# Another order for the prologue and the first chunk of a recurrent block with a quantised FFN

## The chip, the cores and the metric

One Trainium2 chip, one core. The metric is the device time of one execution in microseconds (us). A change of 0.5% is 1.6 us here.

## The reference

Two gated residual layers over x of shape (32, 128, 256), with a context of the same shape. The first is a recurrent "cross attention", the second a feed-forward layer with ternary weights:

```python
# first layer: a scan over the 128 steps of the sequence, on layernorm(x) as q and ctx as k and v
r = decay * r + kt * vt
retained = (qt * r).reshape(B, D)
inp = retained @ Wi.T + bi
gate = sigmoid(inp @ Wg.T + bg)
blended = gate * state + (1.0 - gate) * inp
state = tanh(blended @ A.T + inp @ Bm.T)
out = state @ Wo.T + bo
# second layer
Wq = clip(round(W / (mean(abs(W)) + eps)), -1, 1)          # for W1 and W2
h = relu(layernorm(x) @ Wq1.T + b1);  out = h @ Wq2.T + b2
# both: x = x + tanh(g) * out
```

Only `state` makes a true chain from step to step; all else can be done for many steps at once.

## The kernel before

**Tiling.** The 128 steps are cut into 16 chunks of 8 steps. A chunk has 8 x 32 = 256 columns, and the 256 features lie as two halves of 128 partitions. Nearly every tile of a chunk is therefore 128 x 512. Products keep float accuracy by a split of both factors into a high and a low part: ScalarE writes the high part (`ret_hi`, `inp_hi`, `rest_hi`, `s_hi`, `h_hi`), VectorE the low part (`ret_lo` and so on, L648 to L732), and TensorE adds up high x high, low x high and high x low.

**Pipeline.** A chunk passes through five stages in five successive bodies: `norm` (loads, layer norm), `project` (decay scan `scan` L633, `retain` L642, `inp_product`, `inp_out` L413, `gate_product`, `gate_out` L422, `rest_all` L658, `rest_high`, `rest_low`, `from_inp`, `from_rest`), `chain` (the 8 steps of the recurrence), `attend` (`state_high` L442, `state_low` L691, output product, residual, second norm) and `ffn`. Body c works on chunk c+2, c+1, c, c-1 and c-2 in these stages.

**A step.** For step j, `gated_state` on VectorE waits for the tanh of the step before and writes `m_hi` (L681), `m_all` and `m_lo` (L686). `step` on TensorE multiplies them by A (L1071, L1077), and `tanh_step` on ScalarE (L467) gives the state. The rest of a body is laid between these by hand, in slots j = 0 to 7. There is no scheduler: each engine runs its instructions in the order of its own program, and an instruction that waits on a semaphore holds up all that is behind it on its engine. `prep(...)` on VectorE also waits for the end of its own instruction.

**The prologue** does norm and project of chunk 0 and prepares the weights: `wi` and `wg` in two parts (`whole_low`, L798), maxima of A, Wo and b1 (`mx`, L825 to L829), a transpose and a small product on TensorE that spread the maxima over the partitions (L1193, L1195), powers of two and scales (L835 to L846), and from these `bm`, `aw`, `a`, `wo` in two scaled parts (`scaled_high` L482, `scaled_low` L791).

**`first()`** is body 0, the chain of chunk 0. It also projects chunk 1, takes the mean of |W1| and |W2| (`half_sum` L477, `sums_of_partition`, a product, `threshold`) and begins the ternary weights: a quarter of W1 or W2 is quantised by `side_sign` on ScalarE (L488) and `ternary` on VectorE (L883). There are eight such pairs, placed by the tables `SIGN_AT` and `TERNARY_AT` as (body, slot). Body 2 is the first that has all five stages; it is the first to use them, in its slots 0 to 6. `gates_of_columns` forms the gated bias rows `b2_g` and `bo_g` (L863, L864), which two DMAs of GpSimd add to `x_res` and `x1` (L364, L356).

`keep_warm(n)` issues n matmuls on zeros into a bank that is not in use.

Of the kernel before, what the change touches and what calls it, by code (L numbers as in the profile page):

```python
# [18 lines left out]
def build(nc, x_in, ctx_in, wsq_in, w1_in, w2_in, cols_in, rows_in, out):  # L19
# [33 lines left out]
    with ctx:  # L53
# [93 lines left out]
        act_prep = sem("act_prep")  # L147
        pe_prep = sem("pe_prep")
# [72 lines left out]
        SIGN_AT = {(0, 3): 0, (0, 5): 2, (0, 7): 1, (1, 0): 3, (1, 2): 4, (1, 4): 5, (1, 6): 6, (1, 7): 7}  # L221
        TERNARY_AT = {(0, 4): 0, (0, 6): 2, (1, 1): 1, (1, 3): 3, (1, 5): 4, (2, 0): 5, (2, 1): 6, (2, 3): 7}
# [18 lines left out]
        def step_cols(j):  # L241
# [359 lines left out]
        def _(dve):  # L601
# [745 lines left out]
```

## Time and profile before

| | us |
|---|---|
| median of 3 runs | 320.89 (319.73 to 321.32) |
| profiled execution, its own time | 319.58 |
| its span, first to last instruction | 317.4 |
| TensorE busy in the span | 304.0 (96%) |
| VectorE busy | 283.4 (89%) |
| ScalarE busy | 236.9 (75%) |
| GpSimd busy | 78.5 (25%) |
| first tanh of chunk 0 | starts at 21.15 |
| last tanh of chunk 0 | starts at 35.02 |
| first tanh of chunk 1 | starts at 38.64 |
| first tanh of chunk 2 | starts at 56.19 |

The profiled execution is one execution; the 2.2 us between its time and its span lie ahead of the first and behind the last recorded instruction. A tanh (L467) ends a step of the recurrence, so its start times are the marks along the kernel.

### The profile page before, as it was taken

The numbers are of one execution on the slowest core, as the hardware profiler recorded it, in microseconds if no ns is written. First come the engines' busy times: TensorE is split into PE (matmuls) and PEld (weight loads), VectorE is DVE, ScalarE is ACT, GpSimd is POOL, SyncE is SP. The second block draws the span as 40 slices with busy tenths as digits, with TensorE's granted clock in tenths as the row PEclk, the third lists the DMA queues.
The fourth block names the chain that finished last, engine by engine and source line by source line (L and its number), as shares of the span: only waits on it lengthen the run. The fifth ranks groups of instructions, "written<-read, shape, count | busy, mean of one in ns | idle before, by whom it ended". The sixth has DMA issues, their size and how long they took to land. (4 is left out here: it accounts for less than half of the span.)

```text
span 317.4 us, 10191 instructions
## 1 busy us (share of the span) xinstructions
PE 304.0 (96%) x3818; PEld 278.1 (88%) x3818; DVE 283.4 (89%) x816; ACT 236.9 (75%) x556; POOL 78.5 (25%) x138
## 2 busy tenths in 40 slices
PE   7889979999999999999999999999999999999995
PEld 5767868899999999999999999999999999997784
DVE  5889899999999999999999999999999998968763
ACT  4585548787778787887877787878877777857693
POOL 2021133241231323141412313231414121141230
PEclk9999999999999999999999999999999999999999
DMA  7903405123444435251533434441514314171321
GB/s 283 404 11 101 100 35 82 58 49 50 134 69 136 66 118 84 71 113 33 134 45 132 66 132 66 127 71 59 126 32 135 45 66 66 69 101 36 68 33 66
DMA packets 19399, 29.16 MB, mean 92 GB/s; under 512 B 1840, under 2 KB 10288, under 8 KB 19120
## 3 DMA queue, kind: packets, MB, share of 16 engines
q0 software_dynamic: 8720, 8.39, 18.5%
q1 hardware_dynamic: 10224, 19.93, 17.9%
q10 hardware_dynamic: 432, 0.53, 0.5%
q8 instruction: 15, 0.25, 0.3%
q14 instruction: 8, 0.07, 0.1%
HBM read 16.26 MB, written 4.19 MB: 64 GB/s over the span
## 5 line engine op out<-in xcount | busy, mean ns | idle before, releaser
L467 ACT ACTIVATE state<-pre_ps,sc 128x64 f32<-128x64 f32 x128 | 40.0, 312 | 51.2 <-PE pre_ps L1077 51.0
L457 ACT ACTIVATE hid<-hid_ps,b_s 128x256 f32<-128x256 f32 x120 | 50.2, 470 | 11.4 <-PE hid_ps L1116 9.7
L1116 PE MATMUL hid_ps<-xt_lo,w_q 128*128 128x256 f16 x240 | 55.5, 272 | 0.0
L1128 PE MATMUL y_ps<-w_q,h_lo 128*128 128x256 bf16 x240 | 55.5, 272 | 0.0
L1116 PE MATMUL hid_ps<-xt_hi,w_q 128*128 128x256 f16 x240 | 55.5, 272 | 0.0
L1128 PE MATMUL y_ps<-w_q,h_hi 128*128 128x256 bf16 x240 | 55.5, 272 | 0.0
L1071 PE MATMUL pre_ps<-m_hi,a_hi 128*128 128x32 f16 x508 | 42.6, 179 | 4.5 <-DVE m_hi L681 4.3
L732 DVE TENSOR_TENSOR h_lo<-hid,h_hi 128x512 f16<-128x512 f32 x60 | 41.3, 688 | 3.1 <-ACT h_hi L463 1.4
L1071 PEld LDWEIGHTS pre_ps<-m_hi,a_hi 128*128 128x128 f16 x508 | 33.7, 96 | 10.7 <-DVE m_hi L681 6.5
L1071 PE MATMUL pre_ps<-m_hi,a_lo 128*128 128x32 f16 x508 | 41.5, 177 | 0.0
L463 ACT CAST h_hi<-hid 128x512 f16<-128x512 f32 x60 | 37.1, 619 | 1.9
L1077 PE MATMUL pre_ps<-m_lo,a_hi 128*128 128x32 f16 x508 | 32.4, 178 | 0.3
L681 DVE SCALAR_TENSOR_TENSOR m_hi<-state,gate 128x64 f16<-128x64 f32 x127 | 27.0, 212 | 6.4 <-ACT state L467 6.1
L686 DVE TENSOR_TENSOR m_lo<-m_all,m_hi 128x64 f16<-128x64 f32 x127 | 28.6, 225 | 4.3
L1071 PEld LDWEIGHTS pre_ps<-m_hi,a_lo 128*128 128x128 f16 x508 | 31.7, 96 | 0.6
L683 DVE SCALAR_TENSOR_TENSOR m_all<-state,gate 128x64 f32<-128x64 f32 x127 | 27.8, 219 | 0.0
L356 POOL DMA_DIRECT2D x<-b_g x15 | 18.5, 1231 | 36.4 <-DVE xh L719 36.4
L318 POOL TENSOR_TENSOR ve<-mv,eps 128x2 f32<-128x2 f32 x16 | 4.5, 281 | 88.4 <-DVE mv L616 88.4
L364 POOL DMA_DIRECT2D x_res<-bo_g x15 | 25.0, 1665 | 3.6 <-DVE bo_g L864 3.6
L1128 PEld LDWEIGHTS y_ps<-w_q,h_lo 128*128 128x128 f16 x240 | 23.3, 97 | 2.3
L350 POOL TENSOR_TENSOR ve<-mv,eps 128x2 f32<-128x2 f32 x15 | 3.6, 242 | 87.6 <-DVE mv L713 87.5
L1128 PEld LDWEIGHTS y_ps<-w_q,h_hi 128*128 128x128 f16 x240 | 23.2, 97 | 2.4
(181 smaller groups left out, 916.5 us busy)
## 6 DMA issues: line engine op xcount, KB each, us to landing
x_norm<-x_in SPq DMA_DIRECT2D x16, 256.0 KB, 2.7
cx<-ctx_in SPq DMA_DIRECT2D x16, 256.0 KB, 3.1
x_res<-x_in SPq DMA_DIRECT2D x16, 256.0 KB, 3.3
x_res<-bo_g POOLq DMA_DIRECT2D x16, 256.0 KB, 4.8
x<-b_g POOLq DMA_DIRECT2D x15, 256.0 KB, 3.9
y_out<-y SPq DMA_DIRECT2D x15, 256.0 KB, 2.0
w_raw<-w_in SPq DMA_DIRECT2D x2, 1024.0 KB, 8.4
wsq<-wsq_in SPq DMA_DIRECT2D x3, 256.0 KB, 5.1
```

What stands on the lines that cost most here:

```text
L364: pool.dma_start(x_res[:, chain[1] % 2, :, :], bo_g[:, :].unsqueeze(1).to_broadcast([P, TILES, D]), accum_op=ALU.add).then_inc(bo_added[ch ...
L457: last = nc.scalar.activation(hid[:, p % 2, u, :], hid_ps[p % 2][:, u * N:(u + 1) * N], ACT.Relu, bias=b1_s[:, 2 * p + u:2 * p + u + 1], s ...
L463: nc.scalar.copy(h_hi[:, 2 * p:2 * p + 2, :], hid[:, p % 2, :, :]).then_inc(h_hi_set, 1)
L467: nc.scalar.activation(state[:, q[1] % 2, :, step_cols(j)], pre_ps[q[1] % 2][:, :].rearrange("p (k n) -> p k n", k=K)[:, :, step_cols(j)], ...
L681: nc.vector.scalar_tensor_tensor(out=m_hi[:, :, :], in0=before, scalar=STATE_SCALE, in1=now, op0=ALU.mult, op1=ALU.mult).then_inc(m_hi_set, 1)
L683: nc.vector.scalar_tensor_tensor(out=m_all[:, :, :], in0=before, scalar=STATE_SCALE, in1=now, op0=ALU.mult, op1=ALU.mult).then_inc(m_all_s ...
L686: nc.vector.tensor_tensor(m_lo[:, :, :], m_all[:, :, :], m_hi[:, :, :], ALU.subtract).then_inc(m_lo_set, 1)
L732: nc.vector.tensor_tensor(h_lo[:, 2 * p:2 * p + 2, :], hid[:, p % 2, :, :], h_hi[:, 2 * p:2 * p + 2, :], ALU.subtract).then_inc(h_lo_set, 1)
L1071: nc.tensor.matmul(pre_ps[q[1] % 2][:, m * N + j * B:m * N + (j + 1) * B], w[:, k, m * P:(m + 1) * P], m_hi[:, k, :], start=False, stop=Fa ...
L1077: last = nc.tensor.matmul(pre_ps[q[1] % 2][:, m * N + j * B:m * N + (j + 1) * B], a_hi[:, k, m * P:(m + 1) * P], m_lo[:, k, :], start=Fals ...
L1116: last = nc.tensor.matmul(hid_ps[p % 2][:, u * N:(u + 1) * N], w1_q[:, k, cut], v[:, par, k, :], start=n == 0, stop=n == len(terms) - 1)
L1128: last = nc.tensor.matmul(y_ps[:, t * D:(t + 1) * D], h[:, f, t * P:(t + 1) * P], w2_q[:, f, :], start=f == 0 and t == 0 and h is h_hi, st ...
```

## The change

- `whole_low` for `wi` and `wg` moves from VectorE to GpSimd, behind `xh1_set` of chunk 0; TensorE waits for `pool_prep` there.
- VectorE: two of the maxima come ahead of `ret_low`; the first norm statistics of chunk 1 stand in the wait for the scales; `S_CH` is computed ahead of `inp_low` and the other scales behind `bm_lo` and `aw_lo`; `a_lo` comes ahead of `rest_low` and the scan of chunk 1.
- ScalarE: `bm_hi` and `aw_hi` come ahead of `gate_out`; `half_sum` 1 to 3 move into `first()`; the normalisation of chunk 1 (`norm_apply`) moves from VectorE to ScalarE, with its shift from GpSimd; `inp_out`, `gate_out` of chunk 1 stand one step earlier.
- ScalarE takes over `b2_g` and `bo_g`, behind the last tanh of chunk 0, followed by `side_sign(0)` and `side_sign(2)`, which before lay in slots 3 and 5.
- VectorE: no `ternary` in `first()` any more; the two that were there make the later ones move on by one or two places (last one: slot 4 of body 2), and `wo_lo`, the sums and the threshold move to slot 6.
- TensorE: fewer idle matmuls (65 to 61 ahead of `first()`, 48 to 18 in it), `from_inp` of chunk 1 whole ahead of step 7.
- SP: W1 is loaded in two halves with the loads of chunk 1 between them.

The core of the diff:

```diff
-        SIGN_AT = {(0, 3): 0, (0, 5): 2, (0, 7): 1, (1, 0): 3, (1, 2): 4, (1, 4): 5, (1, 6): 6, (1, 7): 7}
-        TERNARY_AT = {(0, 4): 0, (0, 6): 2, (1, 1): 1, (1, 3): 3, (1, 5): 4, (2, 0): 5, (2, 1): 6, (2, 3): 7}
+        SIGN_AT = {(0, 6): 0, (0, 7): 2, (1, 0): 1, (1, 2): 3, (1, 4): 4, (1, 6): 5, (1, 7): 6, (2, 1): 7}
+        TERNARY_AT = {(1, 0): 0, (1, 1): 2, (1, 3): 1, (1, 5): 3, (2, 0): 4, (2, 1): 5, (2, 3): 6, (2, 4): 7}
...
+            # GpSimd
+            def whole_low(name, high, part, weight):
+                pool.wait_ge(act_prep, adone[name])
+                nc.gpsimd.tensor_tensor(part[:, :, :], wsq[weight][:, :, :], high[:, :, :].bitcast(f32),
+                                        ALU.subtract).then_inc(pool_prep, 1)
             rstd1_of((0, 0))
-            rstd1_of((0, 1))
+            pool.wait_ge(xh1_set, 1)
+            whole_low("wi", wi_hi, wi_lo, WI)
+            whole_low("wg", wg_hi, wg_lo, WG)
+            rstd1_of(NEXT_CHUNK)
+            shift1_of(NEXT_CHUNK)
...
             # ScalarE, prologue
             half_sum(0)
             inp_out((0, 0))
-            half_sum(1)
-            act.wait_ge(dve_prep, done["sc"])
+            act.wait_ge(dve_prep, done["s_ch"])
             scaled_high(bm_hi, BM, S_CH)
+            scaled_high(aw_hi, WA, S_CH)
             gate_out((0, 0))
-            scaled_high(aw_hi, WA, S_CH)
+            act.wait_ge(dve_prep, done["s_a"])
+            scaled_high(a_hi, WA, S_A)
             rest_high((0, 0))
-            scaled_high(a_hi, WA, S_A)
             carry((0, 0))
             square((0, 1))
-            half_sum(2)
...
             # ScalarE, first()
                 tanh_step(CHUNK, 0)
-                half_sum(3).then_inc(act_prep, 1)
+                norm_apply(NEXT_CHUNK)
                 tanh_step(CHUNK, 1)
-                scaled_high(wo_hi, WO, S_WO)
+                half_sum(1)
                 tanh_step(CHUNK, 2)
                 ret_high(NEXT_CHUNK)
+                act.wait_ge(dve_prep, done["sc"])
+                scaled_high(wo_hi, WO, S_WO)
                 tanh_step(CHUNK, 3)
-                side_sign(0)
+                half_sum(2)
+                inp_out(NEXT_CHUNK)
                 tanh_step(CHUNK, 4)
-                inp_out(NEXT_CHUNK)
                 tanh_step(CHUNK, 5)
-                side_sign(2)
+                half_sum(3).then_inc(act_prep, 1)
+                gate_out(NEXT_CHUNK)
                 tanh_step(CHUNK, 6)
-                gate_out(NEXT_CHUNK)
+                rest_high(NEXT_CHUNK)
                 tanh_step(CHUNK, 7)
-                rest_high(NEXT_CHUNK)
                 carry(NEXT_CHUNK)
                 square(THIRD)
-                side_sign(1)
+                act.wait_ge(act_prep, adone["gates"])
+                act.wait_ge(rows_in_s, 16)
+                nc.scalar.mul(b2_g[:, :], rows[:, 1, :], gates[:, 1:2])
+                nc.scalar.mul(bo_g[:, :], rows[:, 0, :], gates[:, 0:1]).then_inc(act_prep, 1)
+                side_sign(0)
+                side_sign(2)
...
             # VectorE, prologue, from the maxima on (new order)
             mx of b1, mx of A; ret_low; mx of Wo; mx_t; mx_d; norm_stats(NEXT_CHUNK); top; bound; pow2; inv; S_CH
             inp_low; norm_mean(NEXT_CHUNK); bm_lo; aw_lo; S_A, I_CH, S_WO, S_X, S_H; rest_all; a_lo; rest_low
             scan(NEXT_CHUNK)
...
             # VectorE, first()
                 gated_state(CHUNK, 1)
-                norm_apply(NEXT_CHUNK)
-                sums_of_partition()
                 gated_state(CHUNK, 2)
                 retain(NEXT_CHUNK)
                 gated_state(CHUNK, 3)
                 ret_low(NEXT_CHUNK)
-                threshold()
-                scaled_low("wo", wo_hi, wo_lo, WO, S_WO)
                 gated_state(CHUNK, 4)
                 norm_stats(THIRD)
                 norm_mean(THIRD)
-                ternary(0)
                 gated_state(CHUNK, 5)
                 inp_low(NEXT_CHUNK)
                 gated_state(CHUNK, 6)
+                scaled_low("wo", wo_hi, wo_lo, WO, S_WO)
+                sums_of_partition()
                 norm_apply(THIRD)
-                ternary(2)
-                gates_of_columns()
-                gated_state(CHUNK, 7)
                 rest_all(NEXT_CHUNK)
+                threshold()
+                gated_state(CHUNK, 7)
                 rest_low(NEXT_CHUNK)
+                gates_of_columns()
...
             # TensorE, first() (new order)
             step 1; normed_t(NEXT_CHUNK); keep_warm(4); step 2; keep_warm(6); step 3; inp_product(NEXT_CHUNK)
             step 4; keep_warm(8); step 5; gate_product(NEXT_CHUNK); step 6; the product of the sums; from_inp(NEXT_CHUNK, 0)
             from_inp(NEXT_CHUNK, 1); step 7; from_rest(NEXT_CHUNK)
```

## Rows read from the trace of the kernel before

**Rows 1.** Busy time by engine in three stretches, with granted clock and DMA

```profile
core 0: us, PE busy (x) PEld busy (x) DVE busy (x) ACT busy (x) POOL busy (x), PEclk, DMA share, GB/s
...
21.15:36.00 14.85, 12.89 (x168) 11.04 (x167) 13.40 (x47) 8.74 (x21) 2.68 (x3) 1.00 0.17 55
36.00:54.87 18.87, 17.16 (x210) 14.86 (x208) 17.34 (x49) 12.12 (x29) 4.98 (x8) 1.00 0.42 85
...
82.00:250.00 168.00, 168.00 (x2196) 157.91 (x2195) 159.00 (x464) 133.48 (x317) 45.00 (x76) 1.00 0.40 92
```

**Rows 2.** Timeline (start, duration, engine, line): hand-over from chunk 0 to chunk 1

```profile
35.02 0.32 ACT L467 ACTIVATE state<-pre_ps,sc 128x64 f32<-128x64 f32 x1 [0.77 <-PE pre_ps L1077]
...
36.03 0.63 ACT L398 ACTIVATE cx<-cx 128x512 f32<-128x512 f32 x1
...
36.56 0.70 ACT L488 ACTIVATE side<-w_raw,thr 128x512 bf16<-128x512 f32 x1
...
37.17 0.62 ACT L442 ACTIVATE s_hi<-state 128x512 f16<-128x512 f32 x1
...
37.82 0.69 DVE L691 SCALAR_TENSOR_TENSOR s_lo<-state,s_hi 128x512 f16<-128x512 f32 x1 [0.65 <-ACT s_hi L442]
...
38.43 1.35 DVE L633 TENSOR_TENSOR_SCAN r<-keep,cx 128x576 f32<-128x576 f32 x1
...
39.70 0.20 DVE L681 SCALAR_TENSOR_TENSOR m_hi<-state,gate 128x64 f16<-128x64 f32 x1
```

**Rows 3.** Timeline of the prologue, VectorE, ScalarE and TensorE

```profile
9.94 0.69 DVE L648 TENSOR_TENSOR ret_lo<-ret,ret_hi 128x512 fp32r<-128x512 f32 x1 [0.15 <-ACT ret_hi L408]
...
11.22 0.68 DVE L829 TENSOR_REDUCE mx<-wsq 128x1 f32<-128x512 f32 x1
...
15.45 0.14 DVE L846 TENSOR_SCALAR sc<-inv 128x1 f32<-128x1 f32 x1
...
16.25 0.82 ACT L422 ACTIVATE gate<-ret_ps,cols 128x256 f32<-128x256 f32 x2
...
19.46 0.37 PE L1027 MATMUL pre_ps<-rest_hi,aw_hi 128*128 128x256 f32 x1
...
21.15 0.31 ACT L467 ACTIVATE state<-pre_ps,sc 128x64 f32<-128x64 f32 x1
```

**Rows 4.** Timeline: GpSimd beside VectorE, and its largest arithmetic instruction

```profile
1.89 0.29 POOL L312 TENSOR_SCALAR_AFFINE_SELECT ident<-ident 128x128 f32<-128x128 f32 x1 [0.25 <-POOL state L310]
...
16.58 0.72 DVE L791 SCALAR_TENSOR_TENSOR bm_lo<-wsq,sc,bm_hi 128x512 fp32r<-128x512 f32 x1
...
16.74 0.61 POOL L318 TENSOR_TENSOR ve<-mv,eps 128x2 f32<-128x2 f32 x1 [10.44 <-DVE mv L616]
```

**Rows 5.** Timeline of chunk 0: first state of VectorE, a short step, the projection of chunk 1

```profile
22.10 0.23 DVE L681 SCALAR_TENSOR_TENSOR m_hi<-state,gate 128x64 f16<-128x64 f32 x1
...
24.12 1.08 DVE L642 TENSOR_TENSOR ret<-ret_ps,r 128x512 f32<-128x512 f32 x1
...
25.06 0.31 ACT L467 ACTIVATE state<-pre_ps,sc 128x64 f32<-128x64 f32 x1 [1.06 <-PE pre_ps L1077]
...
26.39 0.32 ACT L467 ACTIVATE state<-pre_ps,sc 128x64 f32<-128x64 f32 x1 [0.51 <-PE pre_ps L1077]
...
26.77 0.36 PE L1027 MATMUL inp_ps<-ret_hi,wi_hi 128*128 128x256 f32 x1
...
27.80 0.63 PE L1036 MATMUL inp_ps<-ret_lo,wi_hi 128*128 128x256 f32 x4
```

**Rows 6.** Timeline: a ternary piece in chunk 1; state and product of step 5 of chunk 2

```profile
41.19 0.74 DVE L883 SCALAR_TENSOR_TENSOR w_q<-w_raw,thr,side 128x512 bf16<-128x512 f32 x1
...
66.90 0.22 DVE L681 SCALAR_TENSOR_TENSOR m_hi<-state,gate 128x64 f16<-128x64 f32 x1
...
68.11 0.19 PE L1071 MATMUL pre_ps<-m_hi,a_hi 128*128 128x32 f16 x1
```

**Rows 7.** TensorE at the kernel's end: stretch, busy, granted clock, DMA share, GB/s

```profile
312.50:314.50 2.00, 1.27 (x12) 1.00 0.19 66
314.50:315.75 1.25, 0.10 (x1) 1.00 0.00 0
...
316.00:316.50 0.50, 0.00 (x0) 0.50 0.73 252
```

More of the change, by code:

```diff
@@ L245, in build @@
         QUARTERS = 4
-        PREP = ["zero", "keep", "wi_lo", "mx", "wg_lo", "mx_t", "mx_d", "bound", "top", "inv", "s_a", "sc", "bm_lo", "aw_lo",
-                "a_lo", "gpart", "gmean", "thr", "wo_lo", "ternary0", "ternary2", "gates_out"]
-        PREP += [f"ternary{n}" for slot, n in TERNARY_AT.items() if slot > (0, 6)]
+        PREP = ["zero", "keep", "mx", "mx_t", "mx_d", "bound", "top", "inv", "s_ch", "bm_lo", "aw_lo", "s_a", "sc",
+                "a_lo", "wo_lo", "gpart", "gmean", "thr", "gates_out"]
+        PREP += [f"ternary{n}" for n in TERNARY_AT.values()]
         done = {name: n + 1 for n, name in enumerate(PREP)}
-        APREP = ["gates", "wi", "wg", "bm", "aw", "a", "sums", "wo"]
+        APREP = ["gates", "wi", "wg", "bm", "aw", "a", "wo", "sums", "bo_b2"]
+        PPREP = ["wi_lo", "wg_lo"]
+        pdone = {name: n + 1 for n, name in enumerate(PPREP)}
         APREP += [f"side{n}" for n in SIGN_AT.values()]
@@ L827, in _ @@
             nc.vector.tensor_reduce(mx[:, 0:1], wsq[WA][:, :, :], AX.XY, ALU.max, apply_absolute_value=True)
+            ret_low((0, 0))
             dve.wait_ge(wsq_in_s[WO], 16)
             prep("mx", nc.vector.tensor_reduce(mx[:, 1:2], wsq[WO][:, :, :], AX.XY, ALU.max, apply_absolute_value=True))
-            whole_low("wg", wg_hi, wg_lo, WG)
             dve.wait_ge(pe_prep, 1)
@@ L840, in _ @@
             prep("inv", nc.vector.reciprocal(inv[:, :], pow2[:, :]))
+            prep("s_ch", nc.vector.tensor_scalar(S_CH, inv[:, 0:1], WEIGHT_TOP * STATE_SCALE, None, ALU.mult))
+            inp_low((0, 0))
+            norm_mean(NEXT_CHUNK)
+            scaled_low("bm", bm_hi, bm_lo, BM, S_CH)
+            scaled_low("aw", aw_hi, aw_lo, WA, S_CH)
             prep("s_a", nc.vector.tensor_scalar(S_A, inv[:, 0:1], WEIGHT_TOP, None, ALU.mult))
-            nc.vector.tensor_scalar(S_CH, inv[:, 0:1], WEIGHT_TOP * STATE_SCALE, None, ALU.mult)
             nc.vector.tensor_scalar(I_CH, pow2[:, 0:1], 1.0 / (WEIGHT_TOP * STATE_SCALE), None, ALU.mult)
@@ L846, in _ @@
             prep("sc", nc.vector.tensor_scalar(S_H, inv[:, 2:3], HIDDEN_TOP, None, ALU.mult))
-            norm_stats((0, 1))
-            norm_mean((0, 1))
-            scaled_low("bm", bm_hi, bm_lo, BM, S_CH)
             rest_all((0, 0))
-            scaled_low("aw", aw_hi, aw_lo, WA, S_CH)
+            scaled_low("a", a_hi, a_lo, WA, S_A)
             rest_low((0, 0))
-            scan((0, 1))
-            scaled_low("a", a_hi, a_lo, WA, S_A)
+            scan(NEXT_CHUNK)
             def gates_of_columns():
@@ L860, in gates_of_columns @@
                 nc.vector.tensor_scalar(gate_sc[:, 1:2], pow2[:, 2:3], 1.0 / HIDDEN_TOP, gates[:, 1:2], ALU.mult, ALU.mult)
-                nc.vector.tensor_scalar(b1_s[:, :], cols[:, C_B1:C_B1 + F], S_H, None, ALU.mult)
-                dve.wait_ge(rows_in_s, 16)
-                nc.vector.tensor_scalar(b2_g[:, :], rows[:, 1, :], gates[:, 1:2], None, ALU.mult)
-                prep("gates_out", nc.vector.tensor_scalar(bo_g[:, :], rows[:, 0, :], gates[:, 0:1], None, ALU.mult))
+                prep("gates_out", nc.vector.tensor_scalar(b1_s[:, :], cols[:, C_B1:C_B1 + F], S_H, None, ALU.mult))
             def sums_of_partition():
@@ L1188, in _ @@
             keep_warm(WARM["ret"])
-            pe.wait_ge(dve_prep, done["wi_lo"])
+            pe.wait_ge(pool_prep, pdone["wi_lo"])
             inp_product((0, 0))
@@ L1196, in _ @@
             keep_warm(WARM["top"])
+            pe.wait_ge(pool_prep, pdone["wg_lo"])
             gate_product((0, 0))
@@ L1210, in first @@
                 normed_t(NEXT_CHUNK)
+                keep_warm(4)
+                step(CHUNK, 2)
                 keep_warm(WARM_STEP)
-                step(CHUNK, 2)
+                step(CHUNK, 3)
+                inp_product(NEXT_CHUNK)
+                step(CHUNK, 4)
+                keep_warm(8)
+                step(CHUNK, 5)
+                gate_product(NEXT_CHUNK)
+                step(CHUNK, 6)
                 pe.wait_ge(dve_prep, done["gpart"])
                 nc.tensor.matmul(y_ps[:, 0:2], ones[:, :], gpart[:, :], start=True, stop=True).then_inc(pe_prep, 1)
-                keep_warm(WARM_STEP)
-                step(CHUNK, 3)
-                keep_warm(WARM_STEP)
-                inp_product(NEXT_CHUNK)
-                step(CHUNK, 4)
-                keep_warm(WARM_STEP)
-                step(CHUNK, 5)
-                keep_warm(WARM_STEP)
-                gate_product(NEXT_CHUNK)
-                step(CHUNK, 6)
                 from_inp(NEXT_CHUNK, 0)
-                keep_warm(2)
+                from_inp(NEXT_CHUNK, 1)
                 step(CHUNK, 7)
-                from_inp(NEXT_CHUNK, 1)
-                keep_warm(WARM["first_rest"])
                 from_rest(NEXT_CHUNK)
```

30 lines of the change are left out of this document (13 added, 17 removed).

## Prediction, made before the changed kernel ran

> **What bounds the kernel now.** I read the busy time by stretch first, then the start times of the tanh instructions (L467), then the timeline. From 82 to 250 us TensorE is busy for all of 168 us at a granted clock of 1.00 [rows 1]. There the reader is to see that nothing is to be gained behind the first chunks: the change leaves the steady bodies alone, so it can only move the moment at which they begin. From 21.15 to 36.00 and on to 54.87 TensorE is busy 87% and 91%, VectorE 90% and 92% [rows 1]: chunk 0 and chunk 1 are chains, not a full engine.
>
> The question is then which chain hands chunk 0 over to chunk 1. The timeline of 35 to 40 us tells it: last tanh of chunk 0 at 35.02, then on ScalarE square (36.03), a sign (36.56), `s_hi` (37.17); then on VectorE `s_lo` (37.82), the scan of chunk 2 (38.43), and only then the `m_hi` of chunk 1's step 1 (39.70) [rows 2]. That is 4.68 us behind the last tanh, with each instruction starting as the one before it ends. The first tanh of chunk 1 (38.64) is not in this chain. What the change makes of chunk 1 must be read from that `m_hi`.
>
> **Prologue, up to the first tanh (21.15 before).** In my counts a step from one instruction to the next dependent one is its duration plus 0.04, and back to back on one engine its duration less 0.1.
>
> `whole_low` leaves VectorE: twice 0.69, as for `ret_low`, the same form [rows 3]. The first was hidden under `ret_hi`, and a reduction fills its place; the second leaves the path of the maxima. On GpSimd the trace has no such instruction. Its largest is the select over 128 elements, 0.29 [rows 4]. Bounds: below, VectorE's 0.69; above, 0.1 for the start, then (0.29 - 0.1) x 4 for 512 elements, doubled for the second operand: 1.6. I take 1.25, nearer to the upper end, since that row is GpSimd's own.
>
> A second cost: GpSimd and VectorE stand in each other's way. `ve`, a 128x2 instruction, starts at 16.74 and takes 0.61, to 17.35, just behind the end of `bm_lo` (16.58 + 0.72 = 17.30) [rows 4]; both read two SBUF tiles. So `wi_lo` starts when the half scan ends (about 7.95), `wi_lo` ends at 9.2, `wg_lo` at 10.45. TensorE wants `wi_lo` only at 9.9. `ret_low`, ready to go at 9.86 (9.94 before [rows 3]), waits until 10.4 and ends at 11.1; `inp_product` ends 0.1 later than before.
> The Trainium skill, "SBUF — State Buffer", section "SBUF: two separate sides", says that the pair of ports these two share is locked for a whole instruction and the loser waits; the row of `ve` agrees. Its "GPSIMD Engine Reference", section "Elementwise — side-by-side cycle accounting", has 2.6 cycles per element for this operation, an estimate of 1.1 us plus dispatch for 512 elements; the sum by it is the same within 0.1.
>
> Maxima: the Wo reduction ends 11.7 (11.90 before: 11.22 + 0.68 [rows 3]). Without `wg_lo` in between, the transposed maximum, the spread and the powers follow by 12.1, 12.7 and 13.7; the norm statistics of chunk 1 (0.75) stand in that wait and cost 0.3 of it. `S_CH` is there at 14.2. Before, ScalarE waited for the last scale, 15.45 + 0.14 = 15.59 [rows 3]: 1.4 us sooner. But `bm_hi`, `aw_hi` were not all that counted: `inp_low` now stands behind `S_CH` (14.25 to 14.95), and `gate_product` ends at 15.6 instead of 16.2, so `gate_out` starts at 15.65 (16.25 [rows 3]). Then VectorE has `bm_lo`, `aw_lo` (which waits for `aw_hi`, 15.6) and five scales, and reaches `rest_all` at 17.15 (17.33 before): most of the gain is queued away here. `a_lo` fits into the wait for `rest_hi`. `from_rest` starts at 18.55 (19.46 before, where six idle matmuls and the wait behind them held it [rows 3]) and takes 1.7. First tanh: 20.3, so **0.9 sooner**. The split W1 load costs SP's queue one more issue; only W2 and the bias rows are behind it, and nobody waits for them here; chunk 1's x comes sooner.
>
> **Chunk 0 (13.87 us from first to last tanh before).** A step with nothing in its way takes 26.39 - 25.06 = 1.33 [rows 5]. The seven intervals now, each by what ends last:
> - 1.33: step 1. Before, the scan and `a_lo` held its `m_hi` until 22.10 [rows 5], where it could have started at 21.5; both are now done by 20.65.
> - 1.45: the transposes (0.50) and 4 idle matmuls (0.43) behind the ScalarE normalisation stand ahead of step 2.
> - 1.67: `retain` (1.08 [rows 5]) delays `m_hi` a little; then ScalarE has `ret_hi` and `wo_hi` (0.62 and 0.72) ahead of tanh 3.
> - 2.74: `inp_product` takes 27.80 + 0.63 - 26.77 = 1.66 [rows 5], then the two `inp` activations (0.82 by the gate's row [rows 3]) and `inp_hi` (0.62) stand ahead of tanh 4, which is ready 1.1 us earlier. This is a stall that the order itself makes.
> - 1.33: step 5.
> - 2.22: `gate_product` (1.66) waits for `inp_low`, then `gate_out` (0.82) stands ahead of tanh 6.
> - 2.29: `rest_all` waits for the gate, the threshold's two small instructions follow, and only then `m_hi` of step 7.
>
> Sum 13.03, last tanh at 33.3: 1.7 sooner than 35.02. From there TensorE's `from_rest` could give chunk 1's first tanh at 34.9, against 38.64 before. That is what the new order is good for, if the chain of [rows 2] lets it.
>
> **The hand-over.** ScalarE now has behind the last tanh: carry (0.2 each for it and the tanh), square 0.53 (36.03 to 36.56 [rows 2]), `b2_g` and `bo_g`, two signs at 0.61 each (36.56 to 37.17 [rows 2]), and then `s_hi`. For the two bias rows no row has the form: the gate's two activations of the same shape take 0.82 [rows 3], VectorE's two took 0.6; 0.82 is taken. Sum 0.4 + 0.53 + 0.82 + 1.22 = 2.97, against 37.17 - 35.02 = 2.15 before. `s_hi` starts at 36.3. VectorE has nothing else to do until then: `s_lo` 0.65 later, scan 0.61, then `ternary(0)`, which was in chunk 0 and is now in slot 0 of body 1, 1.27 later, and `m_hi` another 0.66 (0.74 less overlap [rows 6]). `m_hi` of step 1: 36.3 + 0.65 + 0.61 + 1.27 + 0.66 = 39.5, against 39.70 [rows 2]. Of 1.7 us won, **0.8 goes to ScalarE's queue and 0.66 to the ternary piece: 0.2 us is left.** POOL's DMA of the bias rows waits for `bo_g` (35.2) and has until 43 to land.
>
> Slots 1 to 7 of body 1 carry the same signs and ternaries as before, so they shift with it. Body 2 has one ternary more (slot 4) and one sign more (slot 1). The ternary moves `m_hi` of step 5 from 66.90 by 0.66; TensorE takes it up at 68.11 [rows 6], so it is covered; without that cover it costs 0.66. The sign delays a tanh that VectorE takes up 0.5 later. I put both at 0.05. The fewer idle matmuls are worth nothing where TensorE waits anyway.
>
> **Sum:** 319.58 - 0.2 + 0.05 = 319.4 for the profiled execution. It lay 1.3 below the median of the runs shown; by the median the forecast is 320.7.
>
> **Rivals.**
> 1. *The lead carries through.* If `s_hi`, scan and ternary did not decide, the steady state would begin with the first tanh of chunk 1: 34.9 against 38.64, -3.7, so 317.2. Half of it (319) if the stalls in slots 4, 6 and 7 are shorter than counted or chunk 1 catches up. For it: TensorE and the projection are truly ready then. Against: [rows 2] show the other chain. 0.25 for faster by over 1.6 us.
> 2. *The granted clock falls.* By my count TensorE does one step and four transposes after 34.9, then waits for `s_lo` until 37.6, works 1.1 us, and waits again until 39.7: about 1.5 us of work in 5. Before, it was filled (87% [rows 1]). At the kernel's end the granted clock went from 1.00 to 0.50 (2.4 to 1.2 GHz) at 316.0, after 1.37 us of busy records in 3.25 [rows 7]. In this place the clock has to fall before about 41 to matter: then each matmul takes twice as long; the 1.1 us between steps 1 and 2 becomes 2.2 and the 1.66 of `inp_product` becomes 3.3 in a chain that has 0.4 us of room: +0.5 to +2.5. With the -0.15 that is 321 to 323. The other side of the forecast; over 1.6 us with chance 0.17.
> 3. *GpSimd is slow.* The subtraction decides from about 1.2 us on, by `ret_low`. At 1.6 `wg_lo` ends at 11.2 and all behind it shifts by 0.7: 321.4. It takes 2.2 us or more to be 1.6 slower. At 0.69 nothing waits: 320.3. Chance 0.05 of slower.
>
> **How the numbers follow.** No change beyond 0.5% (1.6 us, about what a measurement of this kernel can tell): the forecast with small forms of all three, 0.53. Faster 0.25, slower 0.22. The likeliest case's own range is 319.3 to 322.0. The range that holds eight in ten takes in half of the first rival and most of the second: 318.3 to 322.9.
>
> **What would show it.** Right: first tanh near 20.3, last tanh of chunk 0 near 33.3, `s_hi` behind two signs near 36.3, `m_hi` of chunk 1's step 1 near 39.5, first tanh of chunk 2 within 0.4 of 56.19, PEclk 1.00. `wi_lo` between 0.7 and 1.6 on GpSimd. Wrong: a 5 in PEclk about 40 us; a first tanh of chunk 2 before 54.6; GpSimd instructions over 2 us ahead of `ret_low`.

## The result, and the profile after

| | before | after |
|---|---|---|
| median of 20 executions each, taken together | 320.27 (319.54 to 321.95) | 318.91 (318.74 to 320.46) |
| ratio of the two, 95% interval | | 0.9966 (0.9950 to 0.9981) |
| profiled execution, its own time | 319.58 | 318.80 |
| its span | 317.4 | 316.9 |
| first tanh of chunk 0, last tanh of chunk 0 | 21.15, 35.02 | 20.02, 32.92 |
| `m_hi` of chunk 1's step 1 | 39.70 | 39.05 |
| first tanh of chunk 2 | 56.19 | 55.63 |
| last tanh of the kernel | 297.48 | 296.95 |

The changed kernel is 1.1 us faster by the ratio (0.0034 x 320.3). The interval of the ratio leaves out 1, but the gain is smaller than the 0.5% (1.6 us) from which the prediction would have spoken of a change, and the time lies inside its range of 318.3 to 322.9. Some executions of either kernel are about 1.4 us longer than the rest, and a median depends on how many of them it meets. Chunk 0 was done 2.1 us sooner, and 0.65 of it was left two steps later.

The stretches of the changed kernel, in the columns of [rows 1]:

```profile
core 0: us, PE busy (x) PEld busy (x) DVE busy (x) ACT busy (x) POOL busy (x), PEclk, DMA share, GB/s
21.15:36.00 14.85, 12.79 (x164) 10.99 (x163) 10.59 (x39) 11.98 (x29) 1.80 (x3) 1.00 0.22 70
36.00:54.87 18.87, 15.85 (x178) 13.63 (x179) 17.31 (x49) 11.28 (x27) 5.45 (x9) 0.91 0.40 76
...
82.00:250.00 168.00, 168.00 (x2197) 158.03 (x2195) 158.82 (x464) 133.47 (x317) 45.34 (x78) 1.00 0.39 91
```

The steady part is what it was in [rows 1]. In the first chunk VectorE has 2.8 us less to do (10.59 for 13.40) and ScalarE 3.2 more. In the second line the granted clock is 0.91 for 1.00, and TensorE, with fewer idle matmuls, has 178 instructions for 210.

The hand-over from chunk 0 to chunk 1, a timeline of start, duration, engine and line, to be laid beside [rows 2]:

```profile
32.92 0.32 ACT L481 ACTIVATE state<-pre_ps,sc 128x64 f32<-128x64 f32 x1 [0.63 <-PE pre_ps L1082]
...
33.33 0.63 ACT L412 ACTIVATE cx<-cx 128x512 f32<-128x512 f32 x1
33.87 0.49 ACT L565 ACTIVATE b_g<-rows,gates 128x256 f32<-128x256 f32 x1
34.27 0.50 ACT L566 ACTIVATE bo_g<-rows,gates 128x256 f32<-128x256 f32 x1
34.67 1.32 ACT L502 ACTIVATE side<-w_raw,thr 128x512 bf16<-128x512 f32 x2
35.89 0.61 ACT L456 ACTIVATE s_hi<-state 128x512 f16<-128x512 f32 x1
...
36.53 0.69 DVE L711 SCALAR_TENSOR_TENSOR s_lo<-state,s_hi 128x512 f16<-128x512 f32 x1 [2.33 <-ACT s_hi L456]
...
37.14 1.35 DVE L653 TENSOR_TENSOR_SCAN r<-keep,cx 128x576 f32<-128x576 f32 x1
...
37.37 0.27 PE L1094 MATMUL att_ps<-wo_hi,s_hi 128*128 128x256 f16 x1 [2.19 <-DVE s_lo L711]
...
38.41 0.73 DVE L891 SCALAR_TENSOR_TENSOR w_q<-w_raw,thr,side 128x512 bf16<-128x512 f32 x1
39.05 0.22 DVE L701 SCALAR_TENSOR_TENSOR m_hi<-state,gate 128x64 f16<-128x64 f32 x1
```

ScalarE runs without a gap from the last tanh to `s_hi` (35.89 - 32.92 = 2.97), while VectorE idles for 2.33 us and TensorE for 2.19. Then VectorE has `s_lo`, scan and ternary piece ahead of `m_hi` (39.05 - 35.89 = 3.16).

The prologue of the changed kernel, GpSimd's two subtractions and what stands beside and behind them, beside [rows 3]:

```profile
7.30 1.66 POOL L338 TENSOR_TENSOR wi_lo<-wsq,wi_hi 128x512 fp32r<-128x512 f32 x1 [1.06 <-DVE xh L644]
8.92 1.26 POOL L338 TENSOR_TENSOR wg_lo<-wsq,wg_hi 128x512 fp32r<-128x512 f32 x1
...
9.10 0.68 DVE L838 TENSOR_REDUCE mx<-wsq 128x1 f32<-128x512 f32 x1
9.80 0.93 DVE L668 TENSOR_TENSOR ret_lo<-ret,ret_hi 128x512 fp32r<-128x512 f32 x1
10.66 0.68 DVE L841 TENSOR_REDUCE mx<-wsq 128x1 f32<-128x512 f32 x1
...
13.81 0.15 DVE L852 TENSOR_SCALAR sc<-inv 128x1 f32<-128x1 f32 x1
...
15.52 0.84 ACT L436 ACTIVATE gate<-ret_ps,cols 128x256 f32<-128x256 f32 x2 [0.18 <-PE ret_ps L1041]
...
18.38 0.35 PE L1032 MATMUL pre_ps<-rest_hi,aw_hi 128*128 128x256 f32 x1 [0.52 <-DVE a_lo L811]
```

`wg_lo` ends at 10.18, `ret_lo` at 10.73 instead of 10.63 before: it is 0.24 longer than in [rows 3] but starts 0.14 sooner. Of that, 0.09 is the execution's own start: the first norm (`xh`) began at 6.50 here and at 6.59 in the kernel before, and every mark behind it carries the difference.

Then the clock, TensorE's from 38.87 on, by stretches in the columns above:

```profile
38.87:42.28 3.41, 2.92 (x35) 2.24 (x35) 3.34 (x10) 0.93 (x2) 0.00 (x0) 0.65 0.00 0
42.28:45.70 3.42, 3.27 (x37) 2.88 (x33) 3.32 (x14) 1.48 (x4) 1.35 (x5) 0.85 0.33 80
```

The granted clock was 0.50 (1.2 GHz) from 39.92 to 43.34, just behind TensorE's two waits for `s_lo` and `m_hi`. VectorE is busy for 3.34 us of the 3.41 from 38.87 and for 3.39 us of the 3.42 at half clock: it sets the pace, and `m_hi` of steps 2 and 3 stand 43.95 - 41.22 = 2.73 apart, as before (44.59 - 41.86).

### The profile page after: what moved, and what is told of

Same layout as the page of the kernel before. It is cut to its first block and busy times, and to the rows that moved or that the text cites. A ratio compares the mean times of both kernels' runs of the same rounds, so it can differ in the third digit from the quotient of the medians.

```text
span 316.9 us, 10128 instructions
## 1 busy us (share of the span) xinstructions
PE 302.3 (95%) x3784; PEld 276.4 (87%) x3784; DVE 280.9 (89%) x810; ACT 238.5 (75%) x560; POOL 81.9 (26%) x142
## 5 line engine op out<-in xcount | busy, mean ns | idle before, releaser
L364 POOL TENSOR_TENSOR ve<-mv,eps 128x2 f32<-128x2 f32 x15 | 3.7, 249 | 87.3 <-DVE mv L733 87.2
L1121 PEld LDWEIGHTS hid_ps<-xt_hi,w_q 128*128 128x128 bf16 x240 | 23.3, 97 | 2.2
```

Source lines behind the costliest of these rows:

```text
L1121: last = nc.tensor.matmul(hid_ps[p % 2][:, u * N:(u + 1) * N], w1_q[:, k, cut], v[:, par, k, :], start=n == 0, stop=n == len(terms) - 1)
```

## The experiments

Two theories about the path. **Held hand-over**, the prediction's: what ScalarE and VectorE do between the last tanh and `m_hi` takes the lead back. **Lead lost elsewhere**: chunks 1 and 2 take back whatever comes early, so that shortening the hand-over gives nothing. Apart from them, two on the clock: the fall to half is what cost the rest of the lead, or it is free here and dear only in other places. All are edits of the changed kernel; times of the kernel before stand beside them, of the same chip. The first norm began between 6.44 and 6.86 in the profiled executions, so that distances inside an execution compare better than its marks.

**1. State first.** ScalarE's `s_hi` and first tanh of chunk 1 ahead of the bias rows and the signs.

```diff
-                nc.scalar.mul(b2_g ...); nc.scalar.mul(bo_g ...); side_sign(0); side_sign(2)
...
                     if chain:
                         tanh_step(chain, j)
+                    if peeled == 1 and j == 0:
+                        bias_rows(); side_sign(0); side_sign(2)
```

> The changed kernel with one reorder on ScalarE: the high part of chunk 0's state and the first tanh of chunk 1 come ahead of the two bias rows and the signs 0 and 2. Theory A (the chain s_hi, s_lo, scan, ternary piece, m_hi of step 1 of chunk 1 sets the start of all later chunks): s_hi starts at 33.9 instead of 35.89, that m_hi at 37.3 instead of 39.05 (the ternary piece then waits for its sign at 36.6), and all of 1.7 us stays: span about 315.2, ratio to before about 0.991. Rival B (TensorE's later slots, or the lower granted clock, set the pace of chunk 1): m_hi comes sooner but the first tanh of chunk 2 stays near 55.6 and the span near 316.9.

Measured: 318.06 (316.96 to 318.47), before 319.65, ratio 0.9937 (0.9912 to 0.9962). Its hand-over:

```profile
33.11 0.31 ACT L481 ACTIVATE state<-pre_ps,sc 128x64 f32<-128x64 f32 x1 [0.63 <-PE pre_ps L1086]
...
34.05 0.63 ACT L456 ACTIVATE s_hi<-state 128x512 f16<-128x512 f32 x1
...
34.72 0.69 DVE L715 SCALAR_TENSOR_TENSOR s_lo<-state,s_hi 128x512 f16<-128x512 f32 x1 [0.32 <-ACT s_hi L456]
...
36.69 0.75 DVE L895 SCALAR_TENSOR_TENSOR w_q<-w_raw,thr,side 128x512 bf16<-128x512 f32 x1
37.35 0.22 DVE L705 SCALAR_TENSOR_TENSOR m_hi<-state,gate 128x64 f16<-128x64 f32 x1
```

`s_hi` is 0.94 behind the tanh instead of 2.97, `m_hi` at 37.35 instead of 39.05, the first tanh of chunk 2 at 53.85 instead of 55.63: 1.7 us, all of it kept. (Measured from its own last tanh, which was 0.19 later, `m_hi` is 1.9 sooner.) That is the held hand-over, and it rules out a later taker. The profiled execution is one of the two in which the clock held (spans of 315.1 and 315.3); the other four had a mean clock of 0.993 to 0.995 and spans of 316.1 to 316.6, which is why the median gains less.

**2. Bias rows back on VectorE**, the signs left where they are.

```diff
-                nc.scalar.mul(b2_g[:, :], rows[:, 1, :], gates[:, 1:2])
-                nc.scalar.mul(bo_g[:, :], rows[:, 0, :], gates[:, 0:1]).then_inc(act_prep, 1)
+                nc.vector.tensor_scalar(b2_g[:, :], rows[:, 1, :], gates[:, 1:2], None, ALU.mult)
+                prep("gates_out", nc.vector.tensor_scalar(bo_g[:, :], rows[:, 0, :], gates[:, 0:1], None, ALU.mult))
```

> The changed kernel with the two gated bias rows back on VectorE, ahead of chunk 1. Theory A: ScalarE's queue behind the last tanh of chunk 0 is 0.8 us shorter, VectorE has 2.3 us of idle time there, so s_hi starts at 35.1, m_hi of step 1 of chunk 1 at 38.25, span about 316.1, ratio about 0.994. Rival B (that queue does not decide): span 316.9 or a little more, ratio 0.9966.

Measured: 318.29 (317.84 to 319.47), ratio 0.9959 (0.9938 to 0.9979); `m_hi` at 38.22, 0.83 sooner, first tanh of chunk 2 at 54.72, 0.91 sooner. From its own last tanh (32.87) to `m_hi` it took 5.35 instead of 6.13. The two rows cost 0.8, as the sum had them.

**3. The wait filled**: 26 idle matmuls where TensorE waited.

```diff
+                    if peeled == 1 and j == 0:
+                        keep_warm(18)
...
-                        keep_warm(4)
+                        keep_warm(12 if j == 0 else 4)
```

> The changed kernel with 18 idle matmuls ahead of the output product and 8 more behind it in slot 0 of chunk 1's body, where TensorE waits. Theory A (VectorE sets the pace of chunk 1, so the 3.4 us at half the granted clock cost nothing): granted clock 1.00 in 36 to 55, span 316.9 within 0.15, ratio 0.9966 within 0.001. Rival C (the lower clock costs what the prediction priced): 0.5 to 2.5 us faster than the changed kernel, ratio 0.989 to 0.995.

Measured: 319.23 (318.75 to 320.31), ratio 0.9979 (0.9961 to 0.9998); the profiled execution at a clock of 0.999, span 317.0. From `m_hi` of step 1 to the `m_hi` of chunk 2's step 0 it takes 54.40 - 39.23 = 15.17, against 54.30 - 39.05 = 15.25 with the fall; the kernel before, with no fall, took the same 15.17 (54.87 - 39.70). These two marks, first filled, then in the changed kernel:

```profile
39.23 0.22 DVE L701 SCALAR_TENSOR_TENSOR m_hi<-state,gate 128x64 f16<-128x64 f32 x1
...
54.40 0.23 DVE L701 SCALAR_TENSOR_TENSOR m_hi<-state,gate 128x64 f16<-128x64 f32 x1
```

```profile
39.05 0.22 DVE L701 SCALAR_TENSOR_TENSOR m_hi<-state,gate 128x64 f16<-128x64 f32 x1
...
54.30 0.23 DVE L701 SCALAR_TENSOR_TENSOR m_hi<-state,gate 128x64 f16<-128x64 f32 x1
```

In that place the half clock costs 0.1 at most. Eight of its 12 executions had a mean clock of 0.998 or more and spans of 316.9 to 317.3; in four it still fell (0.993), and these had spans of 317.9 to 318.4, about 1 us more. None of the four was profiled; that it fell in other places there is an inference, which experiments 8, 9 and 12 bear out.

**4. The low parts back on VectorE** (`wi_lo`, `wg_lo`), in their order of before.

```diff
-            whole_low("wi", wi_hi, wi_lo, WI)      # GpSimd
-            whole_low("wg", wg_hi, wg_lo, WG)
+            whole_low("wi", ...); ret_low((0, 0)); mx of b1, A, Wo; whole_low("wg", ...); mx_t    # VectorE
```

> The changed kernel with wi_lo and wg_lo back on VectorE in their old places (wi_lo ahead of ret_low and the maxima, wg_lo behind the maxima). Theory A (wg_lo on VectorE stands in the path of the scales): ret_low ends 0.2 sooner (no GpSimd instruction ahead of it), the transposed maximum comes 0.65 later (12.4 instead of 11.78), and all behind it with it: first tanh at 20.7, span 317.5, 0.5 to 0.6 above the changed kernel. Rival (GpSimd's part costs as much by its hold on the shared tiles as it saves): first tanh at 20.0 to 20.2, span 316.9.

Measured: 319.61 (319.33 to 321.43), ratio 0.9982 (0.9962 to 1.0002). The transposed maximum comes at 12.35 instead of 11.78, `S_CH` at 14.37 instead of 13.81, the first tanh at 20.62 instead of 20.02, `m_hi` at 39.66 instead of 39.05. The start of the norm is the same (6.49 and 6.50). So the move to GpSimd is worth 0.6 us, which is nearly all the kernel gained at that `m_hi` (0.65, or 0.56 without its earlier start): there the rest of the new order cancels out.

**5. Ternary pieces one place later** (none in slot 0 of body 1, last in slot 5 of body 2).

```diff
-TERNARY_AT = {(1, 0): 0, (1, 1): 2, (1, 3): 1, (1, 5): 3, (2, 0): 4, (2, 1): 5, (2, 3): 6, (2, 4): 7}
+TERNARY_AT = {(1, 1): 0, (1, 3): 2, (1, 5): 1, (2, 0): 3, (2, 1): 4, (2, 3): 5, (2, 4): 6, (2, 5): 7}
```

> The changed kernel with the ternary pieces one place later each, so that none lies in slot 0 of chunk 1's body and four and one more in the body of chunk 2 (slots 0, 1, 3, 4, 5). Theory A: m_hi of step 1 of chunk 1 at 38.4, 0.65 sooner; chunk 2 covers the fifth piece; span about 316.25, ratio 0.9945. Rival B (chunk 2 has no room for it, or the chain is elsewhere): span 316.9 or up to 0.6 more.

Measured: 319.01 (318.56 to 320.26), ratio 0.9977 (0.9957 to 0.9996), span 316.9 as with the piece. The hand-over:

```profile
36.07 0.61 ACT L456 ACTIVATE s_hi<-state 128x512 f16<-128x512 f32 x1
...
38.59 0.20 DVE L701 SCALAR_TENSOR_TENSOR m_hi<-state,gate 128x64 f16<-128x64 f32 x1
```

By the clock `m_hi` of step 1 is 0.46 sooner, but the whole execution ran 0.18 late up to `s_hi` (36.07 for 35.89). From `s_hi` to `m_hi` it takes 2.52 instead of 3.16: the piece cost 0.64. The lead lasted to the `m_hi` of chunk 2's step 5 (66.42 for 66.97). Then, in this kernel and in the changed one:

```profile
68.19 0.74 DVE L891 SCALAR_TENSOR_TENSOR w_q<-w_raw,thr,side 128x512 bf16<-128x512 f32 x1
68.86 0.22 DVE L701 SCALAR_TENSOR_TENSOR m_hi<-state,gate 128x64 f16<-128x64 f32 x1
```

```profile
66.97 0.22 DVE L701 SCALAR_TENSOR_TENSOR m_hi<-state,gate 128x64 f16<-128x64 f32 x1
...
68.15 0.68 DVE L752 TENSOR_TENSOR h_lo<-hid,h_hi 128x512 f16<-128x512 f32 x1
68.75 0.22 DVE L701 SCALAR_TENSOR_TENSOR m_hi<-state,gate 128x64 f16<-128x64 f32 x1
```

From step 5 to step 6 it takes 2.44 instead of 1.78, so the fifth piece in body 2 cost 0.66 there and put step 6 at 68.86 instead of 68.75. The piece costs what the sum had it cost at the hand-over (0.66), but this way of moving it only moves the cost: body 2 covers four pieces and not a fifth.

**6. Both: state first, as in experiment 1, and the four pieces of body 1 in slots 1, 3, 4 and 5**, four left in body 2.

```diff
+TERNARY_AT = {(1, 1): 0, (1, 3): 2, (1, 4): 1, (1, 5): 3, (2, 0): 4, (2, 1): 5, (2, 3): 6, (2, 4): 7}
```

> State and first tanh first, as in e1_state_first, and the ternary piece of slot 0 of chunk 1's body spread so that the four pieces lie in slots 1, 3, 4 and 5. Theory A: m_hi of step 1 of chunk 1 at 36.6 (37.35 in e1); the piece in slot 4 is covered, since TensorE takes up step 5 about 1 us behind its m_hi; the one in slot 5 costs 0.3. Net 0.4 sooner than e1: span 314.7, ratio about 0.992. Rival: every piece in chunk 1 costs its 0.66 whichever the slot: span 315.1, as e1.

Measured: 316.73 (316.44 to 317.92), before 320.45, ratio 0.9887 (0.9857 to 0.9917), span 314.8. `m_hi` of step 1 at 36.67, but chunk 2's at 52.30, only 0.23 sooner than in the first experiment. What came too late:

```profile
40.42 0.75 DVE L724 SCALAR_TENSOR_TENSOR x<-att_ps,gate_sc,x_res 128x512 f32<-128x512 f32 x1 [0.38 <-DMA x_res<-bo_g]
```

Of the 0.68 us won at step 1 against the first experiment, 0.45 was gone by chunk 2, and 0.38 of it is this wait of VectorE. The transfer of the bias rows, free in the prediction's sum, is next in line as soon as ScalarE writes them behind the state.

**7. Tanh 4 ahead of `inp_out`** on ScalarE.

```diff
                 half_sum(2)
-                inp_out(NEXT_CHUNK)
                 tanh_step(CHUNK, 4)
+                inp_out(NEXT_CHUNK)
```

> The changed kernel with tanh 4 of chunk 0 ahead of inp_out of chunk 1. Theory A (the stall of tanh 4 is made by the order, but gate_product behind it gives most of it back): tanh 4 at 26.0 instead of 27.12, gate_out of chunk 1 at 29.5 instead of 29.90, last tanh of chunk 0 0.4 sooner, span 316.5. Rival D (inp_out first is what the path needs): last tanh of chunk 0 no sooner or later, span 316.9 or more.

Measured: 318.55 (318.19 to 321.37), ratio 0.9949 (0.9916 to 0.9982). Tanh 4 comes 1.55 behind tanh 3 instead of 2.63, but `inp_out` then delays `inp_high` and what waits for it. From first to last tanh chunk 0 takes 12.47 instead of 12.90: 0.43 of the 1.08 are kept.

**8. The changed kernel again**, with a profile.

> The changed kernel as it is, on the same chip as the three others, to read them against: span 316.9, ratio 0.9966.

Measured: 319.87 (318.83 to 320.44), ratio 0.9971 (0.9951 to 0.9991). This profiled execution was a longer one, span 318.3. Its half clock began at 38.87, behind the wait for `s_lo`, and lasted over both stretches:

```profile
38.87:42.28 3.41, 2.73 (x24) 1.89 (x23) 3.34 (x11) 0.93 (x2) 0.00 (x0) 0.50 0.04 6
42.28:45.70 3.42, 3.42 (x28) 3.20 (x26) 3.32 (x12) 0.92 (x2) 1.08 (x3) 0.50 0.29 78
```

`m_hi` of step 1 was 0.41 later than in the first profile (39.46; its norm had begun at 6.86, 0.36 later), chunk 2's 1.37 later (55.67). The second stretch of half clock, with `inp_product` in it from 42.7 to 45.6, cost the difference, 0.96 (from `m_hi` to `m_hi` 16.21 instead of 15.25).

**9. All together**: experiments 6 and 7, and the bias rows between tanh 6 and `rest_high` of chunk 0.

```diff
                 tanh_step(CHUNK, 6)
+                nc.scalar.mul(b2_g ...); nc.scalar.mul(bo_g ...)
                 rest_high(NEXT_CHUNK)
```

> All that the runs before point to: the changed kernel with state and first tanh of chunk 1 first, the four ternary pieces of chunk 1 in slots 1, 3, 4 and 5, tanh 4 ahead of inp_out, and the two bias rows on ScalarE between tanh 6 and rest_high, where ScalarE waits 0.7 us for VectorE. Theory A: against e6_first_slots the wait of the residual for the DMA of the bias row (0.38 us at 40.4) goes, and 0.4 us comes from tanh 4: span 314.0, ratio about 0.987. Rival: the two bias rows delay rest_high and give it back, span 314.4 to 314.8.

**10. All together, filled**: the same with 28 more idle matmuls.

```diff
-                keep_warm(8)                          # ahead of step 5, chunk 0
+                keep_warm(14)
-                        keep_warm(4)                  # body 1, each slot
+                        keep_warm((12, 6, 4, 12, 4, 4, 4, 4)[j])
-            keep_warm(WARM["mx"])
+            keep_warm(WARM["mx"] + 4)
```

> e9_all with 28 more idle matmuls where TensorE waits (behind the maxima, ahead of step 5 of chunk 0, in slots 0, 1 and 3 of chunk 1). Theory A: the granted clock decides nothing in the executions in which it stays at 1.00; the span of those is that of e9_all within 0.2. What it may change is how many executions have a mean clock of 0.995 or less: of the runs before, a third to a half, each about 1.2 us longer. Theory C (those executions come from TensorE's waits in chunk 0 and 1): fewer of them, median 0.3 to 1 us below that of e9_all. Rival: as many as before, or the idle matmuls delay steps by 0.2 to 0.5 us.

Measured: 315.83 (315.77 to 317.14), before 319.53, ratio 0.9887 (0.9868 to 0.9905) for 9; 315.84 (315.80 to 316.01), ratio 0.9881 (0.9866 to 0.9897) for 10. These are the best versions, 3.7 us below the kernel before. Without filling, four executions had spans of 313.8 to 313.9 and two, with a fall of the clock, 315.1 and 315.3; with filling all five lay from 313.9 to 314.2, and the medians are equal. The wait of experiment 6 is gone (`m_hi` of steps 2 and 3 stand 2.74 apart in 9, where 6 had 3.21). The same stretch in the profiled execution of 9 and of 10:

```profile
44.02:47.43 3.41, 3.41 (x21) 3.06 (x21) 2.78 (x8) 0.93 (x2) 0.68 (x1) 0.50 0.00 0
```

```profile
44.02:47.43 3.41, 3.41 (x47) 3.17 (x44) 3.34 (x11) 2.00 (x6) 0.62 (x2) 1.00 0.00 0
```

TensorE's busy time is equal, but it has 21 matmuls in the one and 47 in the other, and VectorE waits. `m_hi` of step 5 and of step 6, again of 9 and of 10:

```profile
44.91 0.22 DVE L702 SCALAR_TENSOR_TENSOR m_hi<-state,gate 128x64 f16<-128x64 f32 x1
...
48.15 0.23 DVE L702 SCALAR_TENSOR_TENSOR m_hi<-state,gate 128x64 f16<-128x64 f32 x1 [1.31 <-ACT state L481]
```

```profile
45.00 0.22 DVE L702 SCALAR_TENSOR_TENSOR m_hi<-state,gate 128x64 f16<-128x64 f32 x1
...
46.84 0.22 DVE L702 SCALAR_TENSOR_TENSOR m_hi<-state,gate 128x64 f16<-128x64 f32 x1
```

In this place (`gate_product`) the step takes 3.24 at half clock and 1.84 at the full one: 1.4 us.

**11. A third subtraction on GpSimd**, into a tile that nobody reads, to see how the engines share.

```diff
             whole_low("wg", wg_hi, wg_lo, WG)
+            nc.gpsimd.tensor_tensor(spare[:, :, :], wsq[WG][:, :, :], wg_hi[:, :, :].bitcast(f32), ALU.subtract)
```

> The changed kernel with a third 128x512 subtraction on GpSimd right behind wg_lo, into a tile that nobody reads, so that GpSimd is busy 1.2 us longer. In the changed kernel ret_low was issued at 9.80 and took 0.93 instead of 0.69, as wg_lo ended at 10.18. If the hold is by turns, ret_low still ends at 10.7 and the third subtraction waits for it, first tanh as before. If GpSimd keeps what it has, ret_low ends at 12.1, the maxima and inp_product shift by up to 1.3 us and the first tanh comes at 21.0 to 21.4.

Measured in one execution, with a profile: 320.4.

```profile
9.05 1.27 POOL L339 TENSOR_TENSOR wg_lo<-wsq,wg_hi 128x512 fp32r<-128x512 f32 x1
...
9.93 0.93 DVE L670 TENSOR_TENSOR ret_lo<-ret,ret_hi 128x512 fp32r<-128x512 f32 x1
...
10.28 1.73 POOL L346 TENSOR_TENSOR spare<-wsq,wg_hi 128x512 f32<-128x512 f32 x1
```

`ret_lo` is no longer than without the third one: it gets its turn when `wg_lo` ends, and the third waits for it (1.73 for 1.27). The first tanh is at 20.20 and `m_hi` of step 1 at 39.24, 0.18 and 0.19 late, of which the later start of the first norm (6.65) makes 0.15. The time of 320.4 is no effect of the added instruction's own: the half clock lay from 47.22 to 50.63, on `gate_product`, and put step 6 at 51.33 where the changed kernel, 0.19 added, has 49.88.

**12. The changed kernel, filled throughout**: 46 idle matmuls, those of 3 and 10 together (the 8 more in slot 0 counted once).

> The changed kernel with 46 more idle matmuls in TensorE's waits (18 ahead of the output product and 8 behind it in slot 0 of chunk 1, 2 and 8 in slots 1 and 3, 6 ahead of step 5 of chunk 0, 4 behind the maxima). e3_filled, with those of slot 0 alone, had a mean clock of 0.993 and 1.2 us more in 4 of 12 executions. Theory C (those come from the waits in chunk 0 and in slots 3 and 4 of chunk 1): nearly all executions at a mean clock of 0.997 or more, span 317.0 to 317.3, median 0.3 us below the changed kernel's. Rival (they come from elsewhere, or fall at random): a third of the executions at 0.993 to 0.995 as in e3_filled.

Measured: 319.11 (318.81 to 319.34), before 319.81, ratio 0.9970 (0.9956 to 0.9983). All 12 executions had a mean clock of 0.998 or more and spans of 316.9 to 317.4. Of 32 executions of the changed kernel none reached 0.997, and 12 had spans of 317.9 to 318.7. TensorE's waits in chunks 0 and 1 are thus what lets the clock fall. Filling them takes away the long executions and leaves the short ones as they were. The median gains nothing that shows: the ratio to the kernel before is that of the changed kernel as it is (0.9966 and 0.9971).

## Why the prediction held, and where it was off

- **Prologue.** Forecast 20.3 for the first tanh, measured 20.02. `S_CH` was forecast for 14.2 (13.81 + 0.15 = 13.96), `gate_out` for 15.65 (15.52), `from_rest` for 18.55 (18.38). The mis-sized term is `ret_low`. The prediction had it wait out two subtractions until 10.4 and end at 11.1; it ended at 10.73. The subtraction itself took what was expected (1.26 for 1.25), but the first ended at 8.96 for 9.2 and the second at 10.18 for 10.45, and `ret_low` was done 0.55 behind that. The start of the kernel also moves by itself: the first norm began at 6.50 and 6.86 in two executions of this same program, and the first tanh (20.02 and 20.41) with it; against the kernel before (6.59) this makes 0.09 of the gain.
- **Chunk 0.** Intervals forecast 1.33, 1.45, 1.67, 2.74, 1.33, 2.22, 2.29; measured 1.32, 1.45, 1.70, 2.63, 1.32, 2.19, 2.29. Sum 13.03 against 12.90. Each stall stands where it was put. The seventh experiment took away the one at tanh 4 and kept 0.43 of it. No run undoes the other moves in chunk 0 one by one; that they make it 0.97 us shorter (13.87 to 12.90) is read from the rows.
- **Hand-over.** From last tanh to `s_hi` forecast 2.97 and measured 2.97: 0.95 up to the bias rows (0.93), 0.80 for these (0.82), 1.22 for the signs (1.22). From `s_hi` to `m_hi` 3.19 forecast, 3.16 measured. Experiments 1, 2 and 5 show the three prices (what stands between the last tanh and the state on ScalarE 1.9, of it the bias rows 0.8, where 0.82 was put; the ternary piece 0.64, where 0.66 was put).
- **The gain.** `m_hi` was forecast 0.2 sooner and came 0.65 sooner: 0.28 of the 0.45 from the prologue (0.09 of it the earlier start), 0.13 from chunk 0, 0.03 from the hand-over. That all three errors lie in the same direction is luck. 0.57 of the 0.65 reached chunk 2 and 0.53 the last tanh, so the fuller body 2 cost 0.04, where 0.05 was put. That first tanh of chunk 2 (55.63) is 0.56 from 56.19, outside the 0.4 that the prediction allowed for being right.
- **Rival 2, the clock.** Its condition came true: the row of the granted clock, in slices of 7.9 us, has a 7 in the slice of 39.6 to 47.5 us,

```profile
PEclk9999979999999999999999999999999999999999
```

  while the prediction had listed a PEclk of 1.00 as a sign of being right and a fall about 40 us as one of being wrong. TensorE did slow down (from 40.17 on the 128x256 matmuls of the output product start 0.21 apart instead of 0.11 and are recorded with 0.42 instead of 0.27 us), yet the price was not +0.5 to +2.5 but at most 0.1. The step that failed is that the 1.1 us between steps 1 and 2 would become 2.2 "in a chain that has 0.4 us of room". Between these steps VectorE is the chain (3.34 busy of 3.41) and TensorE has more room than that: the tanh of step 2 ended at 42.75, and VectorE took it up at 43.95. The price that the rival gave is real later, on `inp_product` (0.96) and `gate_product` (1.4 to 1.5), and by their spans 12 of 32 executions of the changed kernel pay it.
- **Rival 1** fell, as forecast: the lead did not carry through. The first experiment shows that most of it would have, had ScalarE's order been another: 1.7 us more. **Rival 3** fell too.
- **The absolute number.** 320.7 was forecast and 318.91 measured. Of the 1.8 us the kernel accounts for 0.4 to 0.6. The rest is in which executions a median meets. Of the kernel before, 78 executions have their clock on record: 51 of them had one of 0.997 or more and a median time of 319.54, the other 27 one of 320.98; of the changed kernel 20 of 32 had spans under 317.6 and a median of 318.89, the other 12 one of 320.20. Like with like the change is worth 0.65 to 0.8 us; the means over these executions differ by 0.67 (320.11 and 319.44). About 0.2 of it lies outside the recorded span, where the kernel before spends 2.1 us and the changed one 1.9; why is open. The three executions shown of before held two of the long kind, and of the twenty beside the changed kernel ten were long, against five of its own: that makes 0.7 into 1.1 and more. This part of the miss is not the forecast's mechanism but which executions were met.

## What to carry to other kernels

When work is taken off one stage, list what stands between that stage's last result and the first instruction of the next one, on every engine's queue; a lead of 2.1 us was cut to 0.65 by four instructions of ScalarE and one of VectorE that stood ahead of the state or of the `m_hi` behind it, and putting the state first gave 1.7 us back in the executions whose clock held. Then look at what the moved instructions feed: the bias rows, put behind the state, kept a transfer and with it VectorE waiting. A fall of TensorE's clock is to be priced where it lies: next to nothing where another engine sets the pace, over 1 us where a long product does. By the mean clocks it fell in all 32 executions of the changed kernel but made only 12 of them long, so judge it by many.

## What the runs showed of the hardware

- GpSimd subtracts two 128x512 f32 tiles in 1.26 us, against 0.69 on VectorE. The Trainium skill, "GPSIMD Engine Reference", section "Elementwise — side-by-side cycle accounting", has 2.6 cycles per element, an estimate of 1.1 us for 512 elements plus dispatch: the trace agrees.
- GpSimd and VectorE took turns, one whole instruction each, in the one place where a further one was queued on GpSimd (experiment 11). A reduction of VectorE with one SBUF operand (0.68 at 9.10) ran beside `wg_lo` at its usual length, and `ret_low` with two waited. The Trainium skill, "SBUF — State Buffer", section "SBUF: two separate sides", calls the shared pair of ports an exclusive lock, held for a whole instruction, which VectorE takes with two SBUF inputs or in a two-port mode; the trace agrees.
- ScalarE writes a 128x256 f32 row times a scale in 0.50 us, 0.40 apart back to back.
- In this program the half clock of an execution began behind waits of TensorE: at 39.92 behind those for `s_lo` (2.19 us) and `m_hi`, at 38.87 in another execution behind the one for `s_lo`, at 44.02 in experiment 9 and at 47.22 in 11 behind waits for `m_hi`, the longest of 1.0 us in both. It cost from nothing to 1.5 us by the place that it met; with 46 idle matmuls in the waits all of 12 executions had a mean clock of 0.998 or more.
